# A written-out state-space loop in which GpSimd takes three of a step's four elementwise products

## What was changed

The loops over pairs of states are written out as sixteen steps on every engine. In a step VectorE keeps the B product of half 0, read from PSUM, and both scans. GpSimd takes the B product of half 1 and both C products. ScalarE copies B to SBUF (`b_sb`) as it does C. `dBu`, `h` and `hC` get a second buffer each, laid over tiles that are no longer needed; TensorE adds half 1 of a step one step later.

```diff
+        dBu_of = [dBu, Region(at_xpad)("dBu1", [P, 2, TOK])]
+        h_of = [h, Region(at_conv)("h1", [P, 2, TOK])]
+        hC_of = [hC, Region(at_exp)("hC1", [P, 2, TOK])]
+        b_sb = Region(at_bc)("b_sb", [P, 2, TOK])
...
         def ssm_dve(dve):
...
-            def step(n, s):
-                psB = ps[:, 0:2, :].rearrange("p k n -> p (k n)")
-                psC = ps[:, 2:4, :].rearrange("p k n -> p (k n)")
-                dve.wait_ge(S["B"], n + 1)
-                dve.wait_ge(S["scan"], 4 + 2 * n)
+            psB = ps[:, 0:2, :].rearrange("p k n -> p (k n)")
+            for n in range(DS):
+                s = n % 2
+                dve.wait_ge(S["B_sb"], n + 1)
+                if n >= 2:
+                    dve.wait_ge(S["scan"], 2 * n - 3)
+                nc.vector.tensor_tensor(dBu_of[s][:, 0, :], du[:, 0, :], psB, ALU.mult).then_inc(S["dBu0"], 1)
                 for e in range(2):
-                    nc.vector.tensor_tensor(dBu[:, e, :], du[:, e, :], psB, ALU.mult).then_inc(S["dBu"], 1)
-                for e in range(2):
-                    dve.wait_ge(S["dBu"], 2 * n + e + 1)
+                    dve.wait_ge(S[f"dBu{e}"], n + 1)
                     dve.wait_ge(S["dA"], 2 * n + e + 1)
-                    if e:
-                        dve.wait_ge(S["hC1"], n + 1)
-                    nc.vector.tensor_tensor_scan(h[:, e, :], dA[:, s, e, :], dBu[:, e, :], 0.0,
+                    if n >= 2:
+                        dve.wait_ge(S[f"hC{e}"], n - 1)
+                    nc.vector.tensor_tensor_scan(h_of[s][:, e, :], dA[:, s, e, :], dBu_of[s][:, e, :], 0.0,
                                                  ALU.mult, ALU.add).then_inc(S["scan"], 1)
-                dve.wait_ge(S["C_sb"], n + 1)
-                dve.wait_ge(S["scan"], 4 + 2 * n + 1)
-                dve.wait_ge(S["Y"], 2 * n + 1)
-                nc.vector.tensor_tensor(hC[:, 0, :], h[:, 0, :], psC, ALU.mult).then_inc(S["hC0"], 1)
...
         def ssm_pe(pe):
...
+            for n in range(DS):
+                if n + 1 < DS:
+                    pe.wait_ge(S["dBu0"], n + 1)
                     spread(0, n + 1, S["B"])
+                if n:
+                    pe.wait_ge(S["hC1"], n)
+                    add_y(n - 1, 1)
+                if n + 1 < DS:
                     pe.wait_ge(S["C_sb"], n + 1)
                     spread(2, DS + n + 1, S["C"])
+                pe.wait_ge(S["hC0"], n + 1)
+                add_y(n, 0)
+            pe.wait_ge(S["hC1"], DS)
+            add_y(DS - 1, 1)
...
         def ssm_pool(pool):
...
+            def times_b(n):
+                pool.wait_ge(S["B_sb"], n + 1)
+                if n >= 2:
+                    pool.wait_ge(S["scan"], 2 * n - 2)
+                g.tensor_tensor(dBu_of[n % 2][:, 1, :], du[:, 1, :], b_sb[:, n % 2, :], ALU.mult).then_inc(S["dBu1"], 1)
+            def times_c(n, e):
+                pool.wait_ge(S["C_sb"], n + 1)
+                pool.wait_ge(S["scan"], 2 * n + e + 1)
+                if n >= 2:
+                    pool.wait_ge(S["Y"], 2 + 2 * (n - 2) + e + 1)
+                g.tensor_tensor(hC_of[n % 2][:, e, :], h_of[n % 2][:, e, :], c_sb[:, n % 2, :],
+                                ALU.mult).then_inc(S[f"hC{e}"], 1)
+            times_b(0)
+            for n in range(DS):
+                times_c(n, 0)
+                if n + 1 < DS:
+                    times_b(n + 1)
+                times_c(n, 1)
...
         def ssm_act(act):
...
+            for n in range(DS):
+                s = n % 2
+                act.wait_ge(S["B"], n + 1)
+                if n >= 2:
+                    act.wait_ge(S["dBu1"], n - 1)
+                nc.scalar.copy(b_sb[:, s, :], ps[:, 0:2, :].rearrange("p k n -> p (k n)")).then_inc(S["B_sb"], 1)
+                for e in range(2):
+                    if n >= 2:
+                        act.wait_ge(S["scan"], 2 * (n - 2) + e + 1)
+                    nc.scalar.activation(dA[:, s, e, :], delta[:, e, :], ACT.Exp,
+                                         scale=neg_a[:, e, n:n + 1]).then_inc(S["dA"], 1)
+                act.wait_ge(S["C"], n + 1)
+                if n >= 2:
+                    act.wait_ge(S["hC0"], n - 1)
+                    act.wait_ge(S["hC1"], n - 1)
+                nc.scalar.copy(c_sb[:, s, :], ps[:, 2:4, :].rearrange("p k n -> p (k n)")).then_inc(S["C_sb"], 1)
```

More of the change, by code:

```diff
@@ L139, in program @@
         wk_sw = top("wk_sw", [P, DM])
-        ld_const, ld_x, ld_ctx, ld_ssm, ld_gate, ld_att, ld_pos = (
-            sem("ld_const"), sem("ld_x"), sem("ld_ctx"), sem("ld_ssm"), sem("ld_gate"), sem("ld_att"), sem("ld_pos"))
+        ld_const, ld_x, ld_ctx, ld_ssm, ld_gate, ld_pos = (
+            sem("ld_const"), sem("ld_x"), sem("ld_ctx"), sem("ld_ssm"), sem("ld_gate"), sem("ld_pos"))
         set_up = sem("set_up")
@@ L214, in program @@
         diag = sbs("diag", [P, 2, P])
+        at_xpad = sbs.used
         xpad = sbs("xpad", [P, 2, BATCH, SEQ + DC - 1])
+        at_conv = sbs.used
         conv = sbs("conv", [P, 2, TOK])
@@ L219, in program @@
         t_abs = sbs("t_abs", [P, 2, TOK])
+        at_exp = sbs.used
         t_exp = sbs("t_exp", [P, 2, TOK])
@@ L222, in program @@
         du = sbs("du", [P, 2, TOK])
+        at_bc = sbs.used
         bc = sbs("bc", [96, 3, TOK])
@@ L231, in program @@
         gy = t_exp
+        dBu_of = [dBu, Region(at_xpad)("dBu1", [P, 2, TOK])]
+        h_of = [h, Region(at_conv)("h1", [P, 2, TOK])]
+        hC_of = [hC, Region(at_exp)("hC1", [P, 2, TOK])]
+        b_sb = Region(at_bc)("b_sb", [P, 2, TOK])
         names = ["wT", "wTc", "ctxT_ps", "ctxT", "xin_ps", "xpad", "conv", "u", "xdbl_ps",
                     "dt_lo", "bc_cp", "bc_r", "bc3", "dt_ps", "v", "abs", "exp", "plus", "log",
-                    "delta", "du", "far", "na", "B", "C", "dA", "dBu", "scan", "Y", "sz", "gy",
+                    "delta", "du", "far", "B", "C", "dA", "B_sb", "dBu0", "dBu1", "scan", "Y", "sz", "gy",
                     "yT", "X1", "zero", "rows", "C_sb", "hC0", "hC1"]
@@ L385, in spread, with add_y @@
                 mm.then_inc(done, 1)
-            def add_y(e):
+            def add_y(n, e):
                 for th in range(2):
-                    mm = nc.tensor.matmul(ps[:, 4 + 2 * e + th, :], ident[:, :], hC[:, e, th * 512:(th + 1) * 512],
+                    mm = nc.tensor.matmul(ps[:, 4 + 2 * e + th, :], ident[:, :], hC_of[n % 2][:, e, th * 512:(th + 1) * 512],
                                           start=False, stop=False, skip_group_check=True)
@@ L403, in ssm_pe @@
                 mm.then_inc(S["Y"], 1)
-            def step(n, more=True):
-                if more:
-                    pe.wait_ge(S["dBu"], 2 * n + 2)
+            for n in range(DS):
+                if n + 1 < DS:
+                    pe.wait_ge(S["dBu0"], n + 1)
                     spread(0, n + 1, S["B"])
-                pe.wait_ge(S["hC0"], n + 1)
-                add_y(0)
-                if more:
+                if n:
+                    pe.wait_ge(S["hC1"], n)
+                    add_y(n - 1, 1)
+                if n + 1 < DS:
                     pe.wait_ge(S["C_sb"], n + 1)
                     spread(2, DS + n + 1, S["C"])
[L414 to L419, removed]
+                pe.wait_ge(S["hC0"], n + 1)
+                add_y(n, 0)
+            pe.wait_ge(S["hC1"], DS)
+            add_y(DS - 1, 1)
             for b in range(BATCH):
@@ L430, in ssm_pool @@
         def ssm_pool(pool):
[L432 to L439, removed]
+            g = nc.gpsimd
+            def times_b(n):
[16 more added lines that the diff above has]
+                times_c(n, 1)
         def ssm_act(act):
@@ L447, in ssm_act @@
             act.wait_ge(act_order, 1)
-            nc.scalar.mul(neg_a[:, :, :], a_log[:, :, :], -1.0).then_inc(S["na"], 1)
+            nc.scalar.mul(neg_a[:, :, :], a_log[:, :, :], -1.0)
             for th in range(2):
```

## What the kernel has to compute

```python
def step(state, xs):
    d_t, B_t, C_t, u_t = xs
    dA = jnp.exp(d_t[..., None] * A)
    state = state * dA + (d_t * u_t)[..., None] * B_t[:, None, :]
    y_t = jnp.einsum('ben,bn->be', state, C_t)
    return (state, y_t)
_, ys = jax.lax.scan(step, state0, xs)          # over 256 positions
y = jnp.moveaxis(ys, 0, -1) + D[None, :, None] * u
y = y * jax.nn.silu(z)
```

## Baseline

| | |
|---|---|
| time, median of 3 runs | 888.59 us (886.06 to 906.36) |
| span of the profiled execution | 893.2 us |
| VectorE busy | 576.3 us, 65% of the span |
| ScalarE busy | 334.6 us, 37% |
| GpSimd busy | 170.1 us, 19% |
| TensorE matmuls busy | 650.9 us, 73% |
| from 66 to 204 us, 138 us: VectorE, TensorE, ScalarE, GpSimd busy | 135.39, 87.20, 60.53, 32.61 us |

### Profiler output for the unedited kernel

One profiled execution on the slowest core, in us unless ns is written; L12 is line 12 of the kernel. 1 busy time (PEld: TensorE's weight loads), 2 busy tenths in 40 slices (PEclk: granted clock), 3 DMA queues, 4 the chain that ended last, 5 costly groups with the idle time before them and its releaser, 6 DMA issues.

```text
span 893.2 us, 11231 instructions
## 1 busy us (share of the span) xinstructions
PE 650.9 (73%) x3288; PEld 437.7 (49%) x3289; DVE 576.3 (65%) x868; ACT 334.6 (37%) x442; POOL 170.1 (19%) x165
## 2 busy tenths in 40 slices
PE   1463666777469999980734579898871799999993
PEld 1111222324348888870411234443451688888872
DVE  3479999995996656648556466762137555556644
ACT  1254444343333334320100245466511466666630
POOL 1611222222950000007000000000000322222210
PEclk9856989797669999985955699998965899999996
DMA  4100000002001112250056564540034571111104
GB/s 85 35 0 0 0 0 0 0 0 71 0 24 36 36 35 70 92 46 0 36 100 75 63 74 53 108 145 6 1 104 141 204 243 35 35 35 35 35 18 147
DMA packets 53586, 49.70 MB, mean 56 GB/s; under 512 B 7417, under 2 KB 48364, under 8 KB 53548
## 3 DMA queue, kind: packets, MB, share of 16 engines
q1 hardware_dynamic: 51352, 43.34, 21.1%
q0 software_dynamic: 2208, 6.03, 2.1%
HBM read 40.71 MB, written 8.45 MB: 55 GB/s over the span
## 4 chain that ended last, share of the span: by engine, by line
PE 53%; DVE 19%; SPq 10%; issue 7%; DMA 6%; ACT 2%; POOL 1%; DVEq 0%; ACTq 0%; POOLq 0%
PE ps L707 10%; PE ps L1602 9%; SPq L847 9%; PE ps L1587 7%; PE ps L719 5%; PE ps L389 5%; DVE xn L174 3%; PE ps L1596 2%; PE ps L1046 2%; DMA posT<-in_fside_BxSx 2%; DVE arena_high L319 2%; PE ps L1033 2%; DVE arena L264 1%; DVE arena_high L324 1%; PE ps L1022 1%
## 5 line engine op out<-in xcount | busy, mean ns | idle before, releaser
L1206 DVE TENSOR_REDUCE arena<-ps 128x512 f32 (+1 forms) x128 | 84.5, 690 | 49.9 <-PE ps L1022 49.3
L1151 ACT ACTIVATE arena<-ps 128x1024 f32<-128x1024 f32 x64 | 65.1, 1024 | 122.5 <-PE ps L1033 121.9
L389 PE MATMUL ps<-arena_high,ident 128*128 128x512 f32 x128 | 74.8, 716 | 37.9 <-DVE arena_high L324 37.9
L707 PE MATMUL ps<-xr,gu_r 128*128 128x512 f32 x384 | 94.9, 405 | 8.9 <-DVE arena L761 5.5
L1692 DVE TENSOR_TENSOR up_r<-arena,up_r 128x1024 fp32r<-128x1024 f32 x46 | 56.3, 1225 | 65.6 <-ACT up_r L1644 65.6
L1602 PE MATMUL ps<-arena,arena_high 128*128 x368 | 85.0, 385 | 1.9 <-ACT arena_high L1654 1.9
L707 PEld LDWEIGHTS ps<-xr,gu_r 128*128 128x128 f32 x384 | 73.9, 196 | 24.9 <-DVE arena L761 5.9
L1022 PE MATMUL ps<-arena 128*128 (+1 forms) x192 | 45.1, 326 | 41.0 <-DMA arena<-parts_d 30.0
L1602 PEld LDWEIGHTS ps<-arena,arena_high 128*128 128x128 f32 x368 | 69.3, 193 | 11.1 <-issue 2.1
L1587 PE MATMUL ps<-up_r,xt_r 128*128 128x512 f32 x276 | 71.2, 408 | 3.0 <-DVE xt_r L1695 3.0
L319 DVE TENSOR_TENSOR_SCAN arena_high<-arena_high,arena 128x1024 f32<-128x1024 f32 x32 | 71.5, 2274 | 0.0
(11 more groups left out here) (290 smaller groups left out, 1095.2 us busy)
## 6 DMA issues: line engine op xcount, KB each, us to landing
arena<-in_L_ffn_w SPq DMA_DIRECT2D x16, 1024.0 KB, 8.9
arena<-parts_d SPq DMA_DIRECT2D x45, 128.0 KB
parts_d<-arena SPq DMA_DIRECT2D x4, 768.0 KB, 5.0
arena_high<-parts_d SPq DMA_DIRECT2D x18, 128.0 KB
arena<-in_L_ffn_Wg SPq DMA_DIRECT2D x8, 256.0 KB, 2.9
arena<-in_L_ffn_Wu SPq DMA_DIRECT2D x8, 256.0 KB, 3.7
arena<-in_L_ffn_Wd SPq DMA_DIRECT2D x8, 256.0 KB, 2.7
arena<-parts_d SPq DMA_DIRECT2D x18, 64.0 KB
```

Source lines behind the costliest of these rows:

```text
L389: mm = nc.tensor.matmul(ps[:, 4 + 2 * e + th, :], ident[:, :], hC[:, e, th * 512:(th + 1) * 512], start=False, stop=False, skip_group_chec ...
L707: mm = nc.tensor.matmul(ps[:, 2 * f + g, :], gu_r[:, slot, wp, g, c, f * P:(f + 1) * P], xr[:, xp, c, th * 512:(th + 1) * 512], start=(c = ...
L1151: nc.scalar.activation(probs[:, 2 * s + p, :, :, :].rearrange("p a b c -> p (a b c)"), ps[:, 2 + 2 * p:4 + 2 * p, :].rearrange("p a b -> p ...
L1206: v.tensor_reduce(mx[:, slot, :, at].rearrange("p a o -> p (a o)"), ps[:, par, :].rearrange("p (a k) -> p a k", a=2), AX.X, ALU.max).then_ ...
```

## On the chip

The kernel now needs 4.7% more time.

The changed kernel takes 932.89 us (median of 6 runs, 927.84 to 943.42), the kernel before 893.3 us over 6 runs (886.06 to 906.36). The ratio is 1.047, 95% interval 1.040 to 1.054: slower by about 40 us.

A forecast was written before the change was run, and what follows sets the result against it. VectorE was taken to bound the loop at 7.75 us a step; after the change, scans plus GpSimd products plus handovers give 10.7. Sixteen steps give +47, taken as +46: 888.6 + 46 = 934.6, called 934 us, range 906 to 948.

The forecast's parts named there:

- scans with both operands in SBUF and GpSimd's products exclude each other: State-space loop: scans (4.5 us) and GpSimd's three products (6.0 us) cannot overlap, so a step costs their sum, 10.5 us.
- one pair of operations ahead of the loop: Earlier stage: a two-SBUF-operand VectorE operation, 1.23 us alone, took 3.25 and ended 1.1 us after GpSimd's product.
- the uncertain step: State-space loop: scans assumed to behave like the earlier pair; the trace showed no scan beside GpSimd.
- VectorE bounds the loop before: State-space loop before: VectorE is full through each 7.75 us step, with GpSimd working only 2.00 us of it.
- The step after: Changed loop: 4.5 us scans plus 6.0 us GpSimd products plus about 0.2 us handovers, 10.7 us a step.
- handovers: Changed loop: about 0.2 us a step added to the 10.5 us of scans and GpSimd products.
- The sum: Whole loop: 16 x (10.7 - 7.75) = +47 us, taken as +46 us after the loop's ends.
- the ends: Written-out loop ends: extra work nearly cancels with the B product missing in the last step; +47 taken as +46 us.
- predicted 934 us: Whole kernel: 888.6 + 46 = 934.6 us, called 934, range 906 to 948; slower by over 2% given 0.71.
- The rival: Loop: scans and GpSimd run side by side, about 6.3 us a step, kernel 866 us; faster by over 2% given 0.19.

## Review

### Why the prediction was right

- **The main cause: scans with both operands in SBUF and GpSimd's products exclude each other.** The change moved two of VectorE's 1.2 us products to GpSimd, where they and its third product have to run beside scans. A step then costs their sum. It rose from 7.75 to 10.54 us. With the scans' second operand taken from PSUM, and all else in place, the step fell to 6.58 us; with one more GpSimd product, which nobody reads, put beside the scans of the kernel before, it rose from 7.75 to 9.88 us. The prediction drew this from one pair of operations ahead of the loop (a VectorE operation of 1.23 us that took 3.25 beside a GpSimd product) and carried it over to scans, of which the trace before had no example. That was the uncertain step, and it held.
- **VectorE bounds the loop before, at 7.75 us a step: right.** With the loop written out and buffered as in the changed kernel, but the products shared out as before, a step takes 7.76 us and the ratio is 1.004 (0.997 to 1.011), so writing out, second buffers and ScalarE's copy of B are worth nothing measurable either way.
- **The step after, foretold as 4.5 + 6.0 + 0.2 = 10.7 us (scans, GpSimd's products, handovers), was 10.54.** The mechanism was right; that the number is so near is partly luck, since two terms were off and cancelled. GpSimd's three products take 6.6 us, not 6.0, as the kernel with the scans' operand in PSUM shows, where they run back to back at 6.58 us a step. And the turns cost nothing: scans and these products would add up to 4.5 + 6.6 = 11.1 us, 0.6 more than measured. A held scan ends 2.14 us after the GpSimd product before it, where a free one takes 2.29; a held product ends 1.8 or 2.14 us after the scan, where a free one takes 2.0 or 2.35. It looks as if an operation that waits has part of its start behind it when its turn comes.
- **The sum, foretold as +46 us, was +40 by the medians (932.89 against 893.3) and +41.3 in the loop's stage of the two profiles.** The step's excess is 2.79 us and not 2.95, and it counts for the fifteen distances between sixteen steps: 15 x 2.79 = 41.9; the ends took 0.6 off. The predicted 934 us started from a median of 888.59 us, lower than the 893.3 of all six runs, and so the absolute time came closer than the difference, by luck.
- **The rival, side by side at about 6.3 us a step and 866 us, is what the change would have needed.** With the exclusion taken away (a scan operand in PSUM, so that the B products stay unused and the result is not the reference's) a step took 6.58 us, the loop's stage 111.2 us against 133.2 before, and the kernel 0.986 of the time before (0.973 to 0.999). So the split itself had a gain in it; the exclusion ate it and 40 us more.
- **How the cost grows:** with one, two and three products on GpSimd in the written-out loop a step takes 7.76, 8.44 and 10.54 us. The first is free, since it falls beside VectorE's products from PSUM; there are 3.5 us of these in that version. From two on, scans and GpSimd's products together fill the step, and the third adds its whole 2.1 us.

The Trainium skill, SBUF — State Buffer, section "Who interferes with whom", says that a VectorE instruction with at most one SBUF input, outside its 2-port performance modes, does not contend with GpSimd. The runs agree: beside GpSimd the scan with one operand in PSUM keeps 2.29 us and the product from PSUM 1.19 us, where the scan with two operands in SBUF shows 4.42.

### What to carry to other kernels

Before work goes from VectorE to GpSimd, list what VectorE does at that moment by where its operands lie: beside operations with two SBUF operands GpSimd's time was added here, not hidden, and beside those that read PSUM it ran free. Two SBUF tensors are not the only case to look for: right behind the loop of the changed kernel eight VectorE TENSOR_SCALAR of 128x256, each with one tensor and two per-partition scalars in SBUF, take 18.7 us beside GpSimd work, and 2.66 us ahead of the loop with GpSimd idle. The first starts at 262.42, takes 5.00 us and ends 0.16 us after a GpSimd product does. No run took this pair apart, and it is the same in the kernel before (18.72 us), so it is no part of the loss. The busy share won't tell, since held time is booked as busy on both engines: compare the mean of one instruction with what it takes alone, and look for ends that lie one full duration behind the other engine's end. Where the pair can't be avoided, one operand in PSUM took the exclusion away here; it needs free banks.

### What was not expected of the hardware

GpSimd's product of the same shape took two times, which go with where its tiles lie. In the kernel with the scans' operand in PSUM, where nothing holds it, the starts lie 2.32 us apart behind a product whose inputs and output are all in the large tile (127.15 to 129.47), and 1.95 us behind one that reads one input from, and writes to, the other tile (129.47 to 131.42). Half of the changed kernel's C products are of the slow kind, because the second buffers of `h` and `hC` were laid into the large tile, and all its B products are. In the written-out loop with the products shared out as before, where GpSimd has one product a step and nothing holds it, its times alternate between 2.00 and 2.36 us as `h` and `hC` change buffers. At 0.35 us for each of two slow products a step this is 0.7 us a step, some 11 us of the loop's 41 (an estimate from these rows). Whether the inputs' or the output's place does it was not tried, nor the changed kernel with its new buffers elsewhere.
